# One attention-and-FFN layer kernel, all five engines' instruction orders rewritten: five matrix-inversion and state steps moved from VectorE to GpSimd, one moved back, and one pipeline stage fewer

## The chip, the core and the metric

The kernel runs on one core of one Trainium2 chip. The metric is the device time of one execution in microseconds. Three executions of the kernel before took 1564.3, 1564.7 and 1571.59 us; the median is 1564.7 us. The profiled execution is a fourth one: 1557.99 us, of which 1556.2 us lie between its first and its last instruction (the span), with a mean granted TensorE clock of 0.964 of full speed.

## What is computed

The input is x of shape (8, 1024, 256). The reference is one pre-norm layer with gated delta-rule attention and an FP4-quantised FFN:

```python
x = x + attn(layernorm(x));  x = x + ffn(layernorm(x))
# attn: 16 heads of width 16; q, k l2-normalised; alpha, beta = sigmoid gates
for t in range(1024):                        # S is 16 x 16 for each batch row and head
    S = a_t * (S - b_t * (S k_t) k_t^T) + b_t * v_t k_t^T
    o_t = S q_t
# ffn: every operand of each linear is rounded to FP4 in blocks of 16 with scale max|.|/6
h = silu(fp4(x) @ fp4(w_gate).T) * (fp4(x) @ fp4(w_up).T)     # width 704
y = fp4(h) @ fp4(w_down).T
```

All of it is float32.

## The kernel before

**Tiling.** The 1024 time steps are cut into 64 chunks of 16. A tile has 128 rows: 8 batch rows times 16 steps. Within a chunk the recurrence is solved in closed form: a 16 x 16 gram matrix of the keys (and one of keys with queries) for each batch row and head is brought into "lanes" (one matrix for each of the 128 partitions) by a trip through DRAM, scaled by decays, inverted on VectorE, and sent back through DRAM into the block layout that TensorE needs. Only the 16 x 16 state `S` goes from one chunk to the next.

**Stages of one chunk m.** In program names: load `xa`; layer norm (ScalarE `spread_a`, `normal_a`, GpSimd `rstd_of_a`); TensorE `turn_xn_a`, `project_qk`, `project_vg`; VectorE `turn_kq`, `norm_sums`, `norm_floor`, `norm_guess`; GpSimd `newton_steps` (L538, eleven small instructions that refine a reciprocal square root), `gates`, `pack_scales`; VectorE `to_lanes` (L1525); TensorE `gram_low`, `gram_high`; ScalarE `keep_gram`; SyncE `store_gram` and `load_lane` (L427, L446: through DRAM); VectorE `decay_scan`, `decayed_gram` (L1622), `scaled_gram`, then the inversion `fours_a..d`, `eights_a..d`, `whole_a..d`: pairs of a product (`tensor_tensor`) and a sum over it (`tensor_reduce`), each needing the one before; SyncE `store_ta`, `load_tpa` (L437, L416: back through DRAM, eight DMAs); TensorE `read_low`, `read_high` (read of the old state), VectorE `turn_rd`, `read_scaled`, `residual`; TensorE `solve_low`, `solve_high`; ScalarE `keep_w`; TensorE `attend_*`, `update_*`; VectorE `outputs`, `state`; TensorE `turn_o`, `attention_out`; VectorE `keep_x2`; then the FFN: `spread_c`, `rstd_of_c` (GpSimd, L572), `normal_c`, VectorE `x_max` ... `x_take`, GpSimd `x_out` (L557), TensorE `turn_xq`, `gate_up_0..2`, ScalarE `silu`, VectorE `hidden`, `h_max` ... `h_out`, TensorE `turn_hq`, `down_low`, `down_high`, VectorE `keep_out`, SyncE `store_out`.

**Order.** There is no scheduler at run time. Each engine runs a straight line of instructions that is written out by hand: a `head()` that mixes the first chunks with the quantisation and transposition of the FFN weights, and then `turn(n)` for n = 4 to 68, in which every step of that engine stands once, each for another chunk (`at(n - 3, hidden)` is step `hidden` of chunk n - 3). Engines meet only in semaphore waits; an instruction that waits holds up all that stand behind it on its engine, and a SyncE DMA that waits holds up the DMAs behind it. `turn` is at L486 for SyncE, L611 for GpSimd, L911 for ScalarE, L1258 for TensorE and L1863 for VectorE. The turn of SyncE before is

```python
at(n + 3, load_xa); at(n - 1, load_tpa); at(n + 1, store_gram); at(n - 5, store_out)
at(n, store_ta); at(n - 1, load_xc); at(n + 1, load_lane)
```

`load_lane` stands behind `store_ta`, which waits for the end of the inversion (`whole_d`). Some waits are only written for the first and last eight chunks (`at_an_end`, L388).

Helpers have one line for several steps: L372 is `right_by_k` (in `eights_a` and `whole_a`), L379 is `left_by_k` (in `eights_c` and `whole_c`), L969 is `solve` (also used by `attend_*`), L1304, L1309 and L1313 are `to_grid`, `add_magic` and `take_magic` of both quantisations.

Of the kernel before, what the change touches and what calls it, by code (L numbers as in the profile page):

```python
# [6 lines left out]
I32 = mybir.dt.int32  # L7
# [4 lines left out]
P = 128  # L12
# [43 lines left out]
def build(nc, x, w_proj, gate_bias, w_out, w_gu, w_down, out):  # L56
# [32 lines left out]
    with ExitStack() as ctx:  # L89
# [128 lines left out]
        newton_ready = sem("newton_ready")  # L218
# [40 lines left out]
        gc_ready = sem("gc_ready")  # L259
        update_half = sem("update_half")  # L260
        updated = sem("updated")
        state_ready = sem("state_ready")
        aw_half = sem("aw_half")
# [17 lines left out]
        xq_turned = sem("xq_turned")  # L281
        gu0_ready = sem("gu0_ready")
# [22 lines left out]
        w_loaded = sem("w_loaded")  # L305
        gu_a_mag = sem("gu_a_mag")
# [3 lines left out]
        gu_b_inverted = sem("gu_b_inverted")  # L310
        gu_b_scaled = sem("gu_b_scaled")
        gu_b_added = sem("gu_b_added")
        down_w_mag = sem("down_w_mag")
        down_w_quantised = sem("down_w_quantised")
        gu_w1_turned = sem("gu_w1_turned")
        gu_w1_kept = sem("gu_w1_kept")
# [3 lines left out]
        gu_w3_kept = sem("gu_w3_kept")  # L320
        gu_w4_kept = sem("gu_w4_kept")
        gu_w5_turned = sem("gu_w5_turned")
        gu_w5_kept = sem("gu_w5_kept")
        gu_w6_turned = sem("gu_w6_turned")
        gu_w6_kept = sem("gu_w6_kept")
        gu_w7_turned = sem("gu_w7_turned")
        down_w0_turned = sem("down_w0_turned")
# [64 lines left out]
        def _(sp):  # L392
# [3 lines left out]

            def load_gate_up_a():
                sp.dma_start(w_gu_rows[:, 0:GU_A].rearrange("p (j k) -> p j k", k=D),
                             w_gu[0:GU_A_ROWS].rearrange("(j p) k -> p j k", p=P)).then_inc(wga_loaded, 16)

            def load_gate_up_b():
# [3 lines left out]
            def load_down():  # L405
                sp.dma_start(w_down_rows.rearrange("p (j k) -> p j k", k=F),
                             w_down.rearrange("(j p) k -> p j k", p=P)).then_inc(w_down_loaded, 16)

            def load_out_weights():
                sp.dma_start(woutT[:], w_out.rearrange("(c p) n -> p c n", p=P)).then_inc(w_loaded, 16)  # L410
# [5 lines left out]
            def load_tpa(m):  # L416
                sp.wait_ge(ta_stored, 16 * (m + 1))
                if at_an_end(m):
                    sp.wait_ge(w_half, m)
                    sp.wait_ge(w_done, m)  # L420
# [11 lines left out]
            def store_out(m):  # L432
                if at_an_end(m):
                    sp.wait_ge(out_ready, m + 1)
                sp.dma_start(out[m], outb[:]).then_inc(out_stored, 16)

            def store_ta(m):  # L437
                sp.wait_ge(inverse_ready, m + 1)
                sp.dma_start(ta_dram[m & 1].rearrange("(d x) e -> x d e", d=2), ta[:].rearrange("p k s t -> p (k s t)")).then_inc(ta_stored, 16)

            def load_xc(m):
                if at_an_end(m):
                    sp.wait_ge(x2_ready, m)
# [1507 lines left out]
```

## Time and profile before

| | |
|---|---|
| median of three timed executions | 1564.7 us |
| profiled execution, its span | 1557.99 us, 1556.2 us |
| TensorE matmul busy | 1410.6 us, 91% |
| VectorE busy | 1377.6 us, 89% |
| ScalarE busy | 751.3 us, 48% |
| GpSimd busy | 652.3 us, 42% |
| chain that ended last, by engine | VectorE 49%, DMA 18%, TensorE 14%, issue 10% |
| largest line of that chain | DMA lane<-gram_dram, 16% |

Two engines are near full. The busy shares do not say which of them, or which chain between them, sets the length of a turn. That is read from what each waits for in one turn. Starts of neighbouring instructions on VectorE lie about 0.07 us closer than their durations, because the spans of two instructions in a row overlap by that much.

### The profile page before, as it was taken

The page shows a single profiled execution, that of the slowest core. Times are in us where ns is not written, and L with a number is a line of the kernel's source. Part 1 is how long each engine was busy: PE and PEld are TensorE (multiplying, and loading weights), DVE is VectorE, ACT ScalarE, POOL GpSimd, SP SyncE. Part 2 cuts the span into 40 slices and gives each one's busy share as a digit, 9 for nine tenths or more (in the row PEclk, how much of TensorE's full clock was granted, in tenths as well). Part 3 has the DMA queues.
Part 4 walks back from the last instruction along what each step waited for, and adds up shares of the span by engine and source line. Part 5 has one row for each costly group of instructions (what it writes and reads, how often), then busy time and mean ns, then how long its engine had stood idle before and what let it go on. Part 6 is the DMA issues. An engine that isn't in the chain of part 4 may idle for free.

```text
span 1556.2 us, 97899 instructions
## 1 busy us (share of the span) xinstructions
PE 1410.6 (91%) x44194; PEld 943.2 (61%) x44194; DVE 1377.6 (89%) x3549; ACT 751.3 (48%) x2387; POOL 652.3 (42%) x1740
## 2 busy tenths in 40 slices
PE   4689999999999999999999999998998999999886
PEld 2466666666666666566656656665665666666553
DVE  6889899999999999899989989999889999999953
ACT  4355445545544554454455454454455455444331
POOL 4543534444444444344435335344444444433210
PEclk8689999999999999999999999999999999999998
DMA  4333343243334333323433423432432432332310
GB/s 123 63 65 59 58 78 67 52 79 73 57 69 78 72 54 73 77 53 68 79 58 61 78 61 59 78 75 45 78 73 46 79 76 54 68 78 55 58 30 10
DMA packets 450818, 101.85 MB, mean 65 GB/s; under 512 B 407264, under 2 KB 433504, under 8 KB 450400
## 3 DMA queue, kind: packets, MB, share of 16 engines
q1 hardware_dynamic: 450400, 95.59, 32.3%
q8 instruction: 346, 5.67, 1.5%
q14 instruction: 72, 0.59, 0.1%
HBM read 53.59 MB, written 41.94 MB: 61 GB/s over the span
## 4 chain that ended last, share of the span: by engine, by line
DVE 49%; DMA 18%; PE 14%; issue 10%; SPq 4%; ACT 2%; POOL 2%; DVEq 0%; ACTq 0%; POOLq 0%
DMA lane<-gram_dram 16%; DVE prod L379 5%; PE ps_f L1002 4%; DVE prod L372 4%; DVE S L1635 3%; DVE mid L1331 3%; DVE ta L1337 3%; DVE qh_r L1313 3%; SPq L444 2%; DVE ta L1626 2%; DVE rd L1461 2%; DVE ta L1640 2%; DVE rg L1471 2%; DVE KQ L1523 2%; DVE ss L1518 2%
## 5 line engine op out<-in xcount | busy, mean ns | idle before, releaser
L1002 PE MATMUL ps_f<-wguT,xqT 128*128 128x512 f32 (+1 forms) x768 | 365.0, 599 | 4.5 <-ACT hqT L636 3.7
L541 POOL TENSOR_TENSOR newton<-ss,rn 128x32 f32<-128x32 f32 x192 | 61.6, 321 | 431.1 <-DVE rn L1600 414.1
L1009 PE MATMUL ps_c<-wdT,hqT 128*128 128x256 f32 (+1 forms) x768 | 214.1, 407 | 2.0 <-ACT hqT L636 1.1
L1002 PEld LDWEIGHTS ps_f<-wguT,xqT 128*128 128x128 f32 x768 | 134.1, 194 | 96.8 <-issue 69.6
L1009 PEld LDWEIGHTS ps_c<-wdT,hqT 128*128 128x128 f32 (+1 forms) x768 | 131.3, 190 | 39.6 <-issue 22.7
L969 PEld LDWEIGHTS ps_c<-R,tpa 32*32 32x32 f32 x8192 | 87.0, 107 | 96.3 <-issue 95.8
L989 PE MATMUL ps_c<-KQ,S 32*32 32x32 f32 x8192 | 100.7, 198 | 47.9 <-DVE S L1635 44.1
L785 ACT COPY oxT<-ps_c 128x256 f32<-128x256 f32 x64 | 23.8, 372 | 235.0 <-PE ps_c L943 234.8
L1078 PE MATMUL ps_qk<-wprojT,oxT 128*128 128x512 f32 x256 | 134.8, 650 | 1.8 <-issue 1.2
L969 PE MATMUL ps_c<-R,tpa 32*32 32x16 f32 x8192 | 101.7, 181 | 37.1 <-issue 26.2
L969 PEld LDWEIGHTS ps_tr<-W,tpa 32*32 32x32 f32 x8192 | 81.6, 106 | 84.3 <-issue 83.7
L989 PEld LDWEIGHTS ps_c<-KQ,S 32*32 32x32 f32 x8192 | 86.1, 109 | 75.5 <-DVE S L1635 66.8
L995 PEld LDWEIGHTS ps_c<-KQ,KP 32*32 32x32 f32 x8192 | 84.0, 107 | 64.1 <-issue 57.3
L1626 DVE TENSOR_TENSOR ta<-lane,gam 128x512 f32<-128x512 f32 x64 | 45.1, 705 | 79.1 <-DMA lane<-gram_dram 77.3
L550 POOL TENSOR_SCALAR gate_ab<-half_t 128x32 f32<-128x32 f32 x64 | 43.2, 676 | 155.7 <-ACT half_t L702 155.7
L640 ACT ACTIVATE junk_c<-x 128x256 f32<-128x256 f32 x64 | 26.7, 417 | 162.0 <-DVE x L1455 161.9
L995 PE MATMUL ps_c<-KQ,KP 32*32 32x32 f32 x8192 | 98.7, 196 | 6.7 <-ACT KP L770 5.0
L983 PEld LDWEIGHTS ps_qk<-W,ktm 32*32 32x32 f32 x8192 | 83.3, 105 | 35.2 <-issue 34.1
L559 POOL TENSOR_TENSOR xq<-qx_r,qx_scale 128x256 f32<-128x256 f32 x64 | 40.2, 628 | 144.6 <-DVE qx_r L1313 144.6
L983 PE MATMUL ps_qk<-W,ktm 32*32 32x32 f32 x8192 | 97.9, 194 | 3.1 <-issue 2.8
L379 DVE TENSOR_TENSOR prod<-ta,mid 128x64 f32<-128x64 f32 (+1 forms) x192 | 97.7, 537 | 2.1
L969 PE MATMUL ps_tr<-W,tpa 32*32 32x16 f32 x8192 | 94.3, 181 | 1.0 <-ACT W L738 0.5
(171 smaller groups left out, 3413.0 us busy)
## 6 DMA issues: line engine op xcount, KB each, us to landing
gram_dram<-gram SPq DMA_DIRECT2D x64, 256.0 KB, 3.2
lane<-gram_dram SPq DMA_DIRECT2D x64, 256.0 KB
ta_dram<-ta SPq DMA_DIRECT2D x64, 256.0 KB
tpa<-ta_dram SPq DMA_DIRECT2D x512, 32.0 KB, 2.9
xc<-in_x SPq DMA_DIRECT2D x64, 128.0 KB
xa<-in_x SPq DMA_DIRECT2D x64, 128.0 KB, 4.4
out_dram<-outb SPq DMA_DIRECT2D x64, 128.0 KB
wprojT<-in_w_proj SPq DMA_DIRECT2D x1, 800.0 KB, 4.9
```

The costliest lines, as they stand in the source:

```text
L372: return eng.tensor_tensor(prod[:, m * w ** 3:(m + 1) * w ** 3].rearrange("p (i k j) -> p i k j", i=w, k=w), cells(o, o + w, (ROW, w), (0, ...
L379: return eng.tensor_tensor(prod[:, m * w ** 3:(m + 1) * w ** 3].rearrange("p (i k j) -> p i k j", i=w, k=w), cells(o, o, (ROW, w), (0, w), ...
L541: own.step(nc.gpsimd.tensor_tensor(newton[:], ss[:], rn[:], ALU.mult))
L969: last = nc.tensor.matmul(bank[quad(r), h * DH:(h + 1) * DH], tpa[quad(r), m & 1, h % 2 * H8 + h // 2, which].rearrange("p o t -> p (o t)" ...
L983: last = nc.tensor.matmul(ps_qk[rows, cols], ktm[rows, d, pair], W[rows, pair], start=True, stop=True)
L989: last = nc.tensor.matmul(spread[rows, :, c, d], S[rows, 2 * c + d].rearrange("p o i -> p (o i)"), KQ[rows, m % 3, :, c, d], start=True, s ...
L995: last = nc.tensor.matmul(ps_c1[rows, cols], KP[rows, c, d].rearrange("p o s -> p (o s)"), KQ[rows, m % 3, :, c, d], start=True, stop=True)
L1002: last = nc.tensor.matmul(FFN_BANKS[i][:, 0:hi - lo], xqT[:, c, :], wguT[:, c, lo:hi], start=(c == 0), stop=(c == KC - 1))
L1009: last = nc.tensor.matmul(ps_c1[:, 0:D], hqT[0:w, c, :], wdT[0:w, c, :], start=(c == 0), stop=(c == FC - 1))
L1078: last = nc.tensor.matmul(ps_qk[:], oxT[:, 1, c, :], wprojT[:, c, 0:2 * D], start=(c == 0), stop=(c == KC - 1))
L1313: return nc.vector.scalar_tensor_tensor(q["r"][:, 0:n], q["m"][:, 0:n], MAG_BASE * MAGIC, q["r"][:, 0:n], ALU.add, ALU.subtract, reverse1= ...
L1626: nc.vector.tensor_tensor(by_step, lane[:, m & 1].rearrange("p s (k t) -> p s k t", k=2), gam[:, 1:STEPS + 1].unsqueeze(2).broadcast_to([P ...
```

## The change

Nothing is added to what is computed. Every engine's `turn` and `head` get another order, and:

- `eights_c`, `whole_a`, `whole_c`, `key_ends` and `state_decayed` go from VectorE to GpSimd; `x_out` goes from GpSimd to VectorE. On GpSimd the products are written with `left` and `right` in place of `left_by_k` and `right_by_k` (the same products, walked in another order).
- SyncE issues `load_lane` right behind `store_gram`, and `store_ta` last, behind `store_out` and `load_xc`.
- PSUM banks are dealt out anew: the q/k projection has `ps_c0`, the reads, solves and attends have `ps_qk`, gram and update share `ps_tr`, the decays have `ps_vg`.
- Each FFN step is one turn nearer to the attention, so turns run from 4 to 67.

```diff
         def turn(n):                      # SyncE
             at(n + 3, load_xa)
             at(n - 1, load_tpa)
             at(n + 1, store_gram)
-            at(n - 5, store_out)
+            at(n + 1, load_lane)
+            at(n - 4, store_out)
+            at(n - 1, load_xc)
             at(n, store_ta)
-            at(n - 1, load_xc)
-            at(n + 1, load_lane)
...
+            def whole_a(m):               # GpSimd
+                pool.wait_ge(eights_ready, m + 1)
+                right(nc.gpsimd, 0, 8).then_inc(whole_1, 1)
...
+            def state_decayed(m):
+                pool.wait_ge(gc_ready, m + 1)
+                nc.gpsimd.tensor_tensor(S_old[:].rearrange("p g o i -> p g (o i)"), S[:].rearrange("p g o i -> p g (o i)"),
+                                 over(gcs[:], 2 * DH), ALU.mult).then_inc(s_decayed, 1)
...
         def turn(n):                      # GpSimd
-            at(n + 1, newton_steps)
             at(n + 1, gates)
-            at(n, chunk_decays)
-            at(n - 3, x_out)
             at(n + 1, pack_scales)
-            at(n - 2, rstd_of_c)
+            at(n, eights_c)
+            at(n, whole_a)
+            at(n, key_ends)
+            at(n, whole_c)
             at(n + 3, rstd_of_a)
+            at(n - 1, state_decayed)
+            at(n, chunk_decays)
+            at(n + 2, newton_steps)
+            at(n - 1, rstd_of_c)
...
-            for n in range(4, NT + 5):
+            for n in range(4, NT + 4):
                 turn(n)
```

The new turns of the three other engines, in their order (the number is the offset of the chunk to n):

```
TensorE: gate_up_2 -3, gram_low +1, gate_up_0 -3, solve_low -1, gate_up_1 -3, spread_decays -1,
  solve_high -1, down_low -4, attend_low -1, down_high -4, attend_high -1, project_vg +2, turn_o -1,
  update_high -1, update_low -1, turn_xn_a +3, attention_out -1, read_low 0, project_qk +3,
  read_high 0, turn_xq -2, turn_hq -3, gram_high +2
VectorE: residual -1, fours_b 0, x_scale -2, turn_kq +2, fours_c 0, to_lanes +1, fours_d 0,
  x_inverse -2, eights_a 0, lanes_odd +1, x_grid -2, eights_b 0, norm_sums +2, eights_d 0, v_beta +1,
  whole_b 0, x_add -2, norm_floor +2, to_tokens 0, tokens_odd 0, hidden -3, h_max -3, h_scale -3,
  x_take -2, whole_d 0, h_inverse -3, keep_out -4, outputs -1, h_grid -3, decay_scan +1, x_out -2,
  norm_guess +2, biased +2, state -1, h_add -3, keep_x2 -1, h_take -3, h_out -3, read_scales +1,
  decayed_gram +1, turn_rd 0, scaled_gram +1, ones_diagonal +1, x_max -1, fours_a +1, read_scaled 0
ScalarE: keep_hqT -4, spread_a +3, x_magnitude -2, masked_keys -1, keep_gram +1, silu -3, decays +1,
  keep_w -1, keep_gc -1, normal_a +3, keep_raw +2, keep_oT -1, h_magnitude -3, keep_xnT +3,
  spread_c -1, key_decays +1, keep_kp +2, keep_xqT -2, normal_c -1, half_tanh +2, squares +3
```

## Rows read from the trace of the kernel before

**Rows 1.** Stretches: length, busy us of PE, PEld, DVE, ACT, POOL; PEclk; DMA share, GB/s.
```profile
0.00:134.00 134.00, 94.79 (x2923) 62.24 (x2924) 110.40 (x256) 64.07 (x191) 63.09 (x168) 0.82 0.36 80
134.00:1464.00 1330.00, 1246.62 (x40046) 838.75 (x40045) 1217.39 (x3186) 663.68 (x2129) 581.99 (x1556) 0.98 0.35 67
842.57:864.61 22.04, 21.23 (x692) 14.32 (x691) 21.15 (x57) 11.71 (x37) 11.03 (x28) 1.00 0.35 66
```

**Rows 2.** The chain of waits, 860 to 866 us: start, us, what.
```profile
860.52 0.55 SPq L439
...
861.11 0.59 SPq L444
...
861.75 4.36 DMA lane<-gram_dram
```

**Rows 3.** Who waited for whom, whole span: total us, times, longest us.
```profile
DVE ta L1626 <- DMA lane<-gram_dram: 77.3, 56, 2.8
...
PE ps_c L989 <- DVE S L1635: 44.1, 49, 2.4
PE ps_c L969 <- issue: 26.2, 35, 1.6
```

**Rows 4.** TensorE in order of time: start, us, instruction, count, idle before.
```profile
831.26 1.98 PE L1002 MATMUL ps_f<-wguT,xqT 128*128 128x512 f32 x4
...
836.60 0.73 PE L969 MATMUL ps_tr<-W,tpa 32*32 32x16 f32 x64
...
839.39 1.56 PE L1009 MATMUL ps_c<-wdT,hqT 128*128 128x256 f32 x6
```

**Rows 5.** VectorE groups by shape, 400 to 1372 us: busy us, mean ns.
```profile
L379 DVE TENSOR_TENSOR prod<-ta,mid 128x512 f32<-128x512 f32 x43 | 46.4, 1079 | 0.0
L372 DVE TENSOR_TENSOR prod<-ta 128x512 f32<-128x512 f32 x43 | 43.5, 1013 | 0.0
...
L1485 DVE TENSOR_TENSOR S_old<-S,gcs 128x512 f32<-128x512 f32 x42 | 30.9, 735 | 0.0
...
L379 DVE TENSOR_TENSOR prod<-ta,mid 128x64 f32<-128x64 f32 x84 | 18.9, 266 | 1.5
...
L1561 DVE TENSOR_TENSOR kt<-raw,tok 128x256 f32<-128x256 f32 x43 | 17.8, 415 | 0.0
```

**Rows 6.** GpSimd group of x_out, 400 to 1372 us.
```profile
L559 POOL TENSOR_TENSOR xq<-qx_r,qx_scale 128x256 f32<-128x256 f32 x42 | 26.2, 623 | 64.5 <-DVE qx_r L1313 64.5
```

**Rows 7.** GpSimd in time: pack_scales' first, rstd_of_c's and Newton's first and last.
```profile
850.71 0.30 POOL L533 TENSOR_TENSOR pack<-gate_ab,pm 128x64 f32<-128x64 f32 x1
...
853.06 0.18 POOL L522 TENSOR_TENSOR ln_c<-ln_c,inv_d 128x1 f32<-128x1 f32 x1
...
854.24 0.25 POOL L525 TENSOR_TENSOR ln_c<-ln_c 128x1 f32<-128x1 f32 x1
...
863.27 0.25 POOL L541 TENSOR_TENSOR newton<-ss,rn 128x32 f32<-128x32 f32 x1 [7.09 <-DVE rn L1600]
...
867.75 0.60 POOL L546 TENSOR_SCALAR newton<-newton 128x32 f32<-128x32 f32 x1
```

**Rows 8.** VectorE in time: first and last of 19 instructions without a wait between.
```profile
843.69 0.69 DVE L1626 TENSOR_TENSOR ta<-lane,gam 128x512 f32<-128x512 f32 x1 [0.40 <-DMA lane<-gram_dram]
...
850.31 0.70 DVE L1461 STREAM_TRANSPOSE rd<-ps_c 128x512 f32<-128x512 f32 x1
```

**Rows 9.** GpSimd's x_out beside a VectorE instruction with two inputs in SBUF.
```profile
96.45 0.70 DVE L1481 TENSOR_TENSOR R<-vb,rg 128x256 f32<-128x256 f32 x1
...
95.91 0.97 POOL L559 TENSOR_TENSOR xq<-qx_r,qx_scale 128x256 f32<-128x256 f32 x1
```

**Rows 10.** SyncE's issues in time, and the page's row of the eight loads.
```profile
858.08 0.94 SPq L435 DMA_DIRECT2D out_dram<-outb  x1
...
862.96 5.55 SPq L424 DMA_DIRECT2D tpa<-ta_dram  x8
...
tpa<-ta_dram SPq DMA_DIRECT2D x512, 32.0 KB, 2.9
```

More of the change, by code:

```diff
@@ L1743, in head @@
-                eights_b(1)
-                turn_kq(3)
-                to_lanes(2)
-                eights_c(1)
-                norm_sums(3)
-                gu_a_scale()
-                eights_d(1)
-                whole_a(1)
-                norm_floor(3)
-                whole_b(1)
-                key_ends(1)
-                lanes_odd(2)
-                gu_a_inverse()
-                state_decayed(0)
-                whole_c(1)
-                decay_scan(2)
-                whole_d(1)
@@ L1760, in head @@
[L1760 to L1771 removed]
+                eights_b(1)
+                norm_sums(3)
+                eights_d(1)
+                lanes_odd(2)
+                turn_kq(3)
@@ new lines, in head @@
+                down_w_scale()
+                v_beta(2)
+                whole_b(1)
+                gu_a_add()
+                whole_d(1)
+                decay_scan(2)
+                gu_b_inverse()
+                outputs(0)
+                norm_floor(3)
+                norm_guess(3)
+                read_scales(2)
+                gu_b_grid()
+                down_w_inverse()
+                decayed_gram(2)
+                scaled_gram(2)
+                ones_diagonal(2)
+                state(0)
@@ L1854, in head @@
                 h_grid(0)
-                state(2)
-                decayed_gram(4)
-                scaled_gram(4)
-                biased(5)
+                fours_a(4)
+                keep_x2(2)
                 h_add(0)
-                ones_diagonal(4)
+                h_take(0)
+                h_out(0)
+                x_max(2)
+                turn_rd(3)
+                read_scaled(3)
                 read_scales(4)
             def turn(n):
-                at(n - 4, h_take)
-                at(n, fours_a)
@@ L1903, in turn @@
                 at(n - 3, h_grid)
                 at(n + 1, decay_scan)
+                at(n - 2, x_out)
+                at(n + 2, norm_guess)
+                at(n + 2, biased)
+                at(n - 1, state)
+                at(n - 3, h_add)
+                at(n - 1, keep_x2)
+                at(n - 3, h_take)
+                at(n - 3, h_out)
+                at(n + 1, read_scales)
                 at(n + 1, decayed_gram)
-                at(n - 1, state)
+                at(n, turn_rd)
```

1396 lines of the change are left out of this document (689 added, 707 removed).

## The prediction

> **What bounds the kernel now.** I read the stretches first [rows 1], then the chain of waits, then who waits for whom, and last single turns engine by engine. From the fifth `decay_scan` after the start (133.9 us) to the last (1464.0 us) lie 58 turns in 1330 us, 22.93 us a turn. In it TensorE is busy 21.49 us and VectorE 20.99 us [rows 1]: neither fills the turn, so something between them does. One turn without accidents took 22.04 us, with TensorE busy 21.23 and VectorE 21.15 at a granted clock of 1.00, the 2.4 GHz level. The chain shows the link [rows 2]: when the inversion ends, SyncE issues `store_ta` (0.55 us), then `load_xc` (0.59), and only then `load_lane`, which takes 4.36 us until VectorE can start `decayed_gram` of the next chunk. That is 5.7 us of transfers behind the inversion, and from `decayed_gram` (843.69 us) to the end of the inversion (860.5) VectorE works 16.8 us without a gap: together 22.5 us, about the turn. VectorE has some 4 us of other work for these 5.7 us and waits for the rest: 77.3 us in 56 turns [rows 3]. TensorE in turn waits for the new state 44.1 us [rows 3].
>
> The remaining 0.4 us a turn (22.93 against 22.5) are turns in which TensorE stops with no releaser ("issue", 26.2 us in 35 turns before the solves alone, some 0.5 us a turn) [rows 3] or runs slow afterwards: its busy time of 21.49 against 21.23 in the clean turn is 0.26 us of lower granted clock.
>
> **The lane transfer.** The new SyncE order issues `load_lane` directly behind `store_gram`, before `store_out` and `store_ta`. Its wait is then only for the gram. In the new order `keep_gram` ends about 5 us into TensorE's turn, the store and the load need some 4 + 5 us, and `decayed_gram` is wanted near 19 us. The 5.7 us link is gone, and with it the 77.3 us of waits. What is late next is one of three: TensorE itself, a loop over VectorE and GpSimd, or SyncE's loop.
>
> **VectorE's work.** Removed: `whole_c` 1.079, `whole_a` 1.013, `state_decayed` 0.735, `key_ends` 0.415, `eights_c` 2 x 0.266 us [rows 5], 3.77 us; less 0.07 us overlap for each of six instructions, 3.35. Added: `x_out`, as a 256-wide product like `key_ends`, 0.34. So 21.15 - 3.35 + 0.34 = 18.1 us a turn. VectorE is no longer the bound by its work alone.
>
> **TensorE's work.** Same matmuls in other banks: 21.2 us a turn, a floor if it never waits. The stalls without releaser come where 64-matmul groups stand side by side (gram, solve); the new order puts a wide matmul between nearly all of them (only the two updates touch). I cannot price that from this trace: 0 to 0.5 us a turn. With all of the stalls and the slow clock kept, 22.0; with none, 21.2.
>
> **GpSimd's work.** The added steps are not in this trace as GpSimd instructions. 64 elements take 0.30 us [rows 7] and 256 take 0.623 [rows 6], 1.7 ns an element, so 512 elements are estimated at 1.06 us. `eights_c` 0.6, `key_ends` 0.6. Bounds for a 512-wide product: 0.62 (the 256-wide row) to 1.6 (1.06 times 1.08/0.7, the ratio by which VectorE is slower in the products of the inversion than in plain ones of that size). I take 1.06, since the `pack` row also has a scattered pattern. GpSimd's 10.0 us a turn [rows 1] become about 14; not a bound as a sum. But it now sits in a loop.
>
> **The loop over both.** Start at `norm_guess` (chunk n + 2). Newton's eleven instructions took 5.1 us (863.27 to 868.35), then `rstd_of_c` 1.4 (853.06 to 854.49) [rows 7], `normal_c` 0.6, handoffs 0.2: `x_max` can start 7.3 us after the guess. Between the two VectorE has `biased`, `state`, `h_add`, `keep_x2`, `h_take`, `h_out`, `read_scales`, `decayed_gram`, `turn_rd`, `scaled_gram` and a memset. The stretch of 19 instructions from 843.69 to the end of `turn_rd` (7.25 us by starts) [rows 8] holds these and four 256-wide ones and three tiny ones (1.6 us): so 5.65 us. `x_max` waits 1.6 us, and `read_scaled` and `residual` stand behind it, with TensorE's solves behind those. Further waits in the loop: `to_lanes` wants `pack_scales`, which can only start after `rstd_of_c`, `normal_c` and `half_tanh` of the turn before, and took 2.35 us (850.71 to 853.06) [rows 7]: 0.6 us; `eights_d` wants `eights_c` from GpSimd with only `norm_sums` between: 0.1; `whole_b` wants `whole_a` (1.06 + 0.1) with only `v_beta` (0.34) between: 0.85. `whole_c` is covered by `hidden` and `h_max`. Sum: 18.1 + 1.6 + 0.6 + 0.1 + 0.85 = 21.3 us without any quarrel over memory ports. Lower bound 18.95, if only `whole_b` waits as counted and GpSimd is early everywhere else; upper bound 21.3 plus what a slower GpSimd product adds (rival 3).
>
> **The port.** When `x_out` on GpSimd ran beside VectorE, it took 0.97 in place of 0.62 us, and the `residual` that began in it took 0.70 in place of 0.41 [rows 9]: each held the other up. The Trainium skill, "SBUF — State Buffer", section "Who interferes with whom", says that a VectorE instruction with two SBUF inputs and a GpSimd instruction that reads SBUF exclude each other for the whole instruction, the later one waiting. By that rule all long steps now on GpSimd can stop VectorE, which speaks against this change; it is the second rival. For the forecast I take 0.5 us a turn: `state_decayed` (1.06) meets `h_grid` and `decay_scan` half of the time; bounds 0 and 2.8. The loop becomes 21.8.
>
> **SyncE's loop.** `store_ta` is now issued behind `store_out` and `load_xc`, and `store_out` waits for `keep_out`. From `solve_low`: TensorE to the end of `down_high`, 2 x 0.66 solves, 1.9 `gate_up_1`, 0.3, two down halves of 1.5 and 1.7, one attend 0.66 [rows 4], 7.4; `keep_out` 0.4; `store_out` 0.94; `load_xc` 0.59; from `store_ta` to the first `load_tpa` 2.44; eight issues 5.55; landing 2.9 [rows 2, 10]: 20.2 us. Hidden, 1 to 1.5 us from being felt.
>
> **Sum.** TensorE 21.2 to 22.0, the loop 21.8. A turn ends with the later of the two and both have accidents, so I take 22.1 us. 58 turns x (22.93 - 22.1) = 48 us. The start: VectorE is busy 110.4 of 134 us there [rows 1] and loses 3.3 us for each of five chunks, but the weights' quantisation stays: 6 us (0 to 17). The end: `turn_hq` of chunk 61 is a turn earlier: 4 us (0 to 6); one turn fewer is otherwise no gain, since it was empty but for the last store. So the profiled 1558 us become 1500. The median stands 6.7 us above the profiled execution: 1507 us.
>
> **Rivals.**
>
> 1. *TensorE alone is the bound.* The port costs nothing and the stalls go with the spaced groups: 21.3 us a turn. 58 x 1.63 + 10 = 105 us: 1460. For it: both loops then lie at or under 21.3. Against: 0.5 us of stalls a turn have no known cause.
> 2. *The port (slower).* GpSimd's added steps hold VectorE for as long as they last, outside of where VectorE waits for them anyway: `key_ends`, `whole_c`, `state_decayed`, 0.6 + 2 x 1.06 = 2.8 us. The loop is 21.3 + 2.8 = 24.1 us: 58 x 1.17 - 10 = 58 us slower, 1623. It decides from 1.8 us a turn on. For it: [rows 9]. Against: `key_ends` and `whole_c` fall beside `hidden` and `h_max`, which have one input in SBUF.
> 3. *GpSimd is slow at these patterns.* At 1.6 us for `whole_a` and `whole_c` the loop gains 0.5 + 0.2 us: 22.5 and accidents 0.1, 22.6 a turn: 58 x 0.33 + 10 = 29 us: 1536.
> 4. *SyncE's loop.* If `store_out` and the loads land 2.5 us later than the rows say, the wait on `lane` is only exchanged for one on `tpa`: 22.9 a turn, 10 us from the ends: 1555; without these, no change.
>
> **Chances.** Forecast 0.42, rival 1 0.18, rival 2 0.14, rival 3 0.16, rival 4 0.10. Half a per cent, 8 us, is what a measurement of this kernel can tell from none. Faster: forecast, rivals 1, 3 and half of 4, 0.81; the same: half of 4, 0.05; slower: 0.14. The likeliest's own range is 1485 to 1525. The range that I give, 1455 to 1570, leaves out most of rival 2 and a little beyond rival 1.
>
> **What would show it.** In the profile after: no row of VectorE waiting for `lane`; VectorE busy near 18 us a turn, near 19 if the port stretches it; GpSimd's 512-wide products at 1.06 us or at 1.6; VectorE idle before `whole_b` for `prod` (0.85 a turn), before `x_max` for `xn_c` (up to 1.6) and before `to_lanes` for `pack` (0.6); TensorE's wait for `S` gone, its "issue" stalls fewer. The port shows in `h_grid`, `decay_scan` and `x_out` longer than 0.93, 0.72 and 0.41 us while a GpSimd product runs. The prediction is wrong if a turn is above 22.9 us, or if VectorE waits for something not in this list.

## The result, and the profile after

The changed kernel took 1546.28 us (median of four executions, 1544.21 to 1550.75); the kernel before took 1567.33 us beside it. The ratio is 0.9868, 95% interval 0.9831 to 0.9904. So it is 1.3% faster, about a third of what was forecast. The profiled execution spans 1543.2 us where the one of before spans 1556.2.

The stretches of the kernel after, in the columns of [rows 1]: the start, the 58 turns, the end, and one turn without accidents.

```profile
0.00:139.00 139.00, 95.85 (x2946) 63.54 (x2948) 99.81 (x231) 63.98 (x192) 80.38 (x192) 0.82 0.33 76
138.80:1453.80 1315.00, 1232.86 (x39975) 823.93 (x39962) 1084.84 (x2898) 677.27 (x2130) 852.79 (x1849) 0.99 0.34 68
1453.80:1543.20 89.40, 67.36 (x1320) 43.34 (x1320) 48.21 (x102) 23.58 (x66) 9.72 (x20) 0.83 0.13 28
910.05:932.42 22.37, 21.17 (x709) 14.30 (x709) 18.75 (x51) 11.79 (x38) 14.88 (x33) 1.00 0.37 76
```

From the fifth `decay_scan` after the start (139.0 us) to the last (1454.5) a turn takes 22.68 us, where it was 22.93: 58 x 0.25 = 15 us. The start is 5 us longer (139.0 against 133.9), the end 3.5 us shorter. VectorE's work fell to 18.75 us a turn, and GpSimd's grew to 14.88.

The page's shares of the chain that ended last. GpSimd, 2% of it in the kernel before, now holds a third of it, and the DMA's 18% is 2%:

```profile
PE 37%; POOL 34%; DVE 12%; issue 8%; ACT 6%; DMA 2%; SPq 1%; POOLq 0%; ACTq 0%; DVEq 0%
```

Who waited for whom in the kernel after, in the columns of [rows 3]:

```profile
DVE qx_amax L1336 <- ACT xn_c L841: 60.0, 47, 2.3
DVE mid L1376 <- POOL prod L361: 57.8, 62, 2.5
DVE rd L1667 <- PE ps_qk L1031: 40.7, 46, 1.9
DVE S L1629 <- PE ps_tr L1025: 30.5, 41, 1.9
DVE packT L1486 <- POOL pack L546: 26.0, 61, 3.5
...
PE ps_qk L1031 <- issue: 36.6, 41, 1.7
PE ps_tr L1025 <- issue: 29.8, 29, 2.1
```

VectorE's wait for `lane` has gone from 77.3 us to one of 0.8 us, and TensorE's wait for `S` from 44.1 us to 1.2. In their place VectorE waits for `xn_c` (over the 58 turns 0.93 us a turn, up to 1.6 was forecast), for `whole_a`'s product (0.91, forecast 0.85) and for `pack` (0.36, forecast 0.6), the three waits that the prediction named. It also waits for TensorE, in `turn_rd` (L1667, 0.67 us a turn) and in `state` (L1629, 0.45), which the prediction's list does not have. TensorE's own stops without releaser have grown: over the 58 turns they are 1.10 us a turn, and were 0.50.

The chain of waits through one turn (start, us, what) closes on itself in 22.37 us, from one `decay_scan` (L1603) to the next:

```profile
910.36 0.72 DVE gam L1603
911.09 0.32 DVE xq L1609
911.40 0.10 DVE rn L1614
911.57 0.26 POOL newton L584
...
917.21 0.22 POOL newton L589
...
918.78 0.60 ACT xn_c L841
...
919.89 0.77 POOL pack L530
...
922.21 0.35 DVE packT L1486
...
924.88 1.14 POOL prod L361
...
928.27 1.09 POOL prod L367
...
930.87 1.00 POOL S_old L575
931.88 0.83 POOL gcm L579
932.73 0.72 DVE gam L1603
```

Newton's steps take 5.86 us here (911.57 to 917.43). Behind `whole_c` the chain stays on GpSimd: `rstd_of_a`, `state_decayed` (S_old), `chunk_decays` (gcm), and `decay_scan` waits for the last.

TensorE over the same turn needs just as long: 21.17 us busy, and one stop of 1.20 us (start, us, instruction, count, idle before):

```profile
912.55 0.70 PE L1031 MATMUL ps_qk<-KQ,S 32*32 32x32 f32 x59
914.45 0.25 PE L1031 MATMUL ps_qk<-KQ,S 32*32 32x32 f32 x5 [1.20 <-issue]
```

21.17 + 1.20 = 22.37: two bounds of one length.

### The profile page after: what moved, and what is told of

It is laid out like the page before. It is cut to its first block, busy times and chain, and to the rows that moved or that the text cites. A ratio compares the mean times of both kernels' runs of the same rounds, so it can differ in the third digit from the quotient of the medians.

```text
span 1543.2 us, 97724 instructions
## 1 busy us (share of the span) xinstructions
PE 1395.9 (90%) x44194; PEld 930.6 (60%) x44194; DVE 1232.8 (80%) x3229; ACT 764.8 (50%) x2387; POOL 942.7 (61%) x2060
## 3 DMA queue, kind: packets, MB, share of 16 engines
q8 instruction: 346, 5.67, 1.5%
## 4 chain that ended last, share of the span: by engine, by line
PE 37%; POOL 34%; DVE 12%; issue 8%; ACT 6%; DMA 2%; SPq 1%; POOLq 0%; ACTq 0%; DVEq 0%
PE ps_f L1044 9%; PE ps_c L1051 6%; PE ps_qk L1011 5%; POOL newton L585 3%; POOL newton L584 3%; POOL newton L587 3%; PE ps_c L1193 3%; POOL prod L361 3%; POOL prod L367 2%; PE ps_qk L1031 2%; PE ps_tr L1025 2%; POOL pack L530 2%; PE ps_tr L1037 2%; POOL S_old L575 2%; POOL rn L588 2%
## 5 line engine op out<-in xcount | busy, mean ns | idle before, releaser
L367 POOL TENSOR_TENSOR prod<-ta,mid 128x64 f32<-128x64 f32 (+1 forms) x192 | 112.6, 604 | 114.8 <-DVE mid L1376 114.7
L1051 PEld LDWEIGHTS ps_c<-wdT,hqT 128*128 128x128 f32 (+1 forms) x768 | 131.5, 190 | 39.4 <-issue 22.5
L1031 PEld LDWEIGHTS ps_qk<-KQ,S 32*32 32x32 f32 x8192 | 88.7, 108 | 110.2 <-issue 90.5
L1031 PE MATMUL ps_qk<-KQ,S 32*32 32x32 f32 x8192 | 107.4, 196 | 38.6 <-issue 36.6
L1193 PE MATMUL ps_c<-wprojT,oxT 128*128 128x512 f32 x256 | 134.2, 649 | 4.3 <-issue 2.8
L1025 PE MATMUL ps_tr<-W,ktm 32*32 32x32 f32 x8192 | 95.5, 196 | 29.8 <-issue 29.8
L1037 PEld LDWEIGHTS ps_tr<-KQ,KP 32*32 32x32 f32 x8192 | 84.6, 106 | 60.6 <-issue 52.3
L1037 PE MATMUL ps_tr<-KQ,KP 32*32 32x32 f32 x8192 | 99.9, 195 | 12.9 <-ACT KP L830 6.8
L1025 PEld LDWEIGHTS ps_tr<-W,ktm 32*32 32x32 f32 x8192 | 84.1, 106 | 45.6 <-issue 44.8
L1011 PE MATMUL ps_qk<-W,tpa 32*32 32x16 f32 x8192 | 95.2, 181 | 5.2 <-issue 4.1
L1011 PE MATMUL ps_qk<-R,tpa 32*32 32x16 f32 x8192 | 93.3, 180 | 4.2 <-DMA tpa<-ta_dram 3.2
```

The source lines that it names most:

```text
L367: return eng.tensor_tensor(products(m, w), cells(o, o, (ROW, w), (1, w), (0, w)), y.unsqueeze(1).broadcast_to([P, w, w, w]), ALU.mult)
L1011: last = nc.tensor.matmul(bank[quad(r), h * DH:(h + 1) * DH], tpa[quad(r), m & 1, h % 2 * H8 + h // 2, which].rearrange("p o t -> p (o t)" ...
L1025: last = nc.tensor.matmul(ps_tr[rows, cols], ktm[rows, d, pair], W[rows, pair], start=True, stop=True)
L1031: last = nc.tensor.matmul(spread[rows, :, c, d], S[rows, 2 * c + d].rearrange("p o i -> p (o i)"), KQ[rows, m % 3, :, c, d], start=True, s ...
L1037: last = nc.tensor.matmul(ps_tr[rows, cols], KP[rows, c, d].rearrange("p o s -> p (o s)"), KQ[rows, m % 3, :, c, d], start=True, stop=True)
L1051: last = nc.tensor.matmul(ps_c1[:, 0:D], hqT[0:w, c, :], wdT[0:w, c, :], start=(c == 0), stop=(c == FC - 1))
```

## The experiments

Each table gives the time beside that of the kernel before in the same job. The kernel before takes 1566 us in some jobs and 1586 to 1591 in others, the changed one 1546.28, 1546.39 and 1547.54 in three. So the change saves 21 us in the first job and 40 and 38 us in the other two, and the same kernel's ratio is 0.987 in one and 0.975 in the others. Ratios are compared only between jobs in which the kernel before took about as long (e1 to e4 stand beside 1566 us, all others beside 1586 to 1591). Across that border the times of kernels made from the changed one are compared. The turn is read from the one profiled execution, which can lie off the median (by 14 us in e5).

### What made the gain

| | this / before, us | ratio, 95% | us a turn |
|---|---|---|---|
| e5, line alone | 1553.63 / 1590.73 | 0.9774 (0.9727 to 0.982) | 22.69 |
| e9, the change | 1546.39 / 1586.6 | 0.9748 (0.9723 to 0.9774) | 22.75 |
| e10, change without the line | 1554.48 / 1586.6 | 0.9803 (0.9773 to 0.9832) | 22.81 |
| e11, offload alone | 1570.75 / 1586.6 | 0.986 (0.9808 to 0.9912) | |
| e13, line alone | 1550.11 / 1585.82 | 0.9766 (0.9729 to 0.9804) | 22.77 |
| e14, line and offload | 1555.27 / 1585.82 | 0.9801 (0.9763 to 0.9839) | 22.88 |
| e15, the change | 1547.54 / 1585.82 | 0.9752 (0.9712 to 0.9791) | 22.72 |
| e16, line, in place | 1526.97 / 1590.8 | 0.9616 (0.957 to 0.9661) | 22.52 |
| e17, e16 and offload | 1520.8 / 1590.8 | 0.96 (0.9527 to 0.9672) | 22.29 |

**e5 and e13.** The kernel before, with one line of SyncE's turn moved:

```diff
             at(n + 1, store_gram)
+            at(n + 1, load_lane)
             at(n - 5, store_out)
             at(n, store_ta)
             at(n - 1, load_xc)
-            at(n + 1, load_lane)
```

> The kernel before with one line moved: in SyncE's turn load_lane stands right behind store_gram, as in the changed kernel; all else as before. Claim of the prediction: the link inversion, store_ta, load_xc, load_lane is what holds the turn at 22.5 us. With the line moved, load_lane waits only for the stored gram. In the trace of before the gram is stored at 857.7 us + 3.2 = 860.9 and load_lane was issued at 861.75: it comes 0.8 us earlier, but store_ta is pushed behind this wait by as much. If the link holds the turn, it falls by 0.4 to 0.8 us: 0.965 to 0.985 of before. If the order on SyncE does nothing without the work moved to GpSimd, it stays within 0.5%.

> The kernel before with load_lane right behind store_gram, as e5, now in one job with the change. Theory (the link over DRAM was most of what the change took away, and the offload pays for itself only in part): 1548 to 1560 us, above the change by 0 to 10 us. Rival (the transfer line explains all of the gain and the rest of the change nothing): the same as e15 within 3 us. Other rival (it was the job that made e5 look good): a ratio above 0.99 to the kernel before.

The one line gives 0.977 in both jobs. e15, the whole change beside e13, is 2.6 us faster than it, with overlapping intervals: for the time, the rest of the change was worth next to nothing. What stands in the way of more is one row of e13's waits; the lane row is gone, and this stands in its place:

```profile
DVE ta L1626 <- DMA ta_dram<-ta: 63.3, 57, 2.7
```

`decayed_gram` (L1626) writes `ta`, which `store_ta` of the chunk before must have read. That is a second link over the end of the inversion. In the kernel before, the wait for `lane` ended last and hid it.

**e9 and e15** are the change unedited, for comparison.

> The changed kernel itself, unedited, as the yardstick for the three beside it on the same chip. Where the kernel before ran at 1590.7 us (job of e5 to e8) its turn hung on a chain of DRAM transfers; the changed kernel has no such wait in its chain, so where the kernel before takes 1590 this one should still take 1540 to 1550 (0.97), and where before takes 1565, 0.987. If the chip made all kernels slower alike, the ratio stays 0.987 everywhere.

> The change, unedited, for comparison on the same chip. 1546 us whatever the chip, as in two jobs before (1546.28 and 1546.39); its ratio to the kernel before between 0.97 and 0.99.

**e10.** The change with SyncE's old order (`store_out`, `store_ta`, `load_xc`, `load_lane`).

> The changed kernel with SyncE's turn in the order of before: store_out, store_ta, load_xc, load_lane. In the changed kernel VectorE has ten us of work between the end of the inversion and decayed_gram, so the 5.7 us of transfers behind the inversion should be hidden and tpa comes a little earlier. Theory now (the turn is held by TensorE with its stalls and by the loop over GpSimd): equal to e9 within 0.5%. The prediction's view (the early load_lane is what took the link away): 77 us of waits for lane come back, 1 to 3% slower than e9.

It loses 8 us against e9, and VectorE's waits for `lane` stay small, at 6.2 us where the change has 0.8:

```profile
DVE mid L1376 <- POOL prod L361: 57.6, 62, 2.5
DVE rd L1667 <- PE ps_qk L1031: 41.6, 42, 2.2
DVE qx_amax L1336 <- ACT xn_c L841: 40.0, 37, 1.9
...
DVE ta L1660 <- DMA lane<-gram_dram: 6.2, 12, 1.4
```

VectorE's new order puts over 7 us of other work between `whole_d` and `decayed_gram`, and that hides nearly all of the old transfer too. The link was cut twice over: by the line alone (e5, e13) or by the new order of VectorE with the moved work (e10). Of e10's 8 us some 5 are these waits at most; its stops of TensorE are 1.39 us a turn against e9's 1.23, and how the two share the loss is open.

**e11 and e14.** In the kernel before `eights_c`, `whole_a` and `whole_c` go to GpSimd in every turn, and the other steps keep their order; e14 has e13's line besides.

```diff
         def turn(n):                      # VectorE
...
-            at(n, eights_c)
...
-            at(n, whole_a)
...
-            at(n, whole_c)
         def turn(n):                      # GpSimd
...
             at(n - 3, x_out)
             at(n + 1, pack_scales)
+            at(n, eights_c)
             at(n - 2, rstd_of_c)
+            at(n, whole_a)
+            at(n, whole_c)
```

> The kernel before with only the products moved: eights_c, whole_a and whole_c in the turns run on GpSimd, all orders as before. VectorE loses 2.6 us of work a turn. But the inversion stays one chain: each product takes as long on GpSimd (1.13 and 1.13 for 1.01 and 1.08, 0.56 for 0.53) plus two handoffs, and VectorE, whose next steps stand in the old order, has little to do beside it, while the transfers behind it stay in the loop. Theory: the turn grows by 0.3 to 1.5 us, 1.01 to 1.06 of before. Rival (VectorE's load was the bound): the turn falls by 1 us or more, 0.96.

> The kernel before with load_lane right behind store_gram, and with eights_c, whole_a and whole_c on GpSimd, the orders otherwise as they were. e11 (the offload without the line) waited 1.5 us a turn for lane. If the two add up (VectorE loses 2.6 us of work and the lane link is gone), 1535 to 1550 us. If the offload only moves waits (VectorE waits for whole_a and whole_c with nothing put between, 1.1 us each, which is what it saved in work), the same as e13 within 4 us. Slower than e13 by over 8 us if GpSimd's products are late because Newton's steps stand ahead of them.

e14 is 5.2 us slower than e13, and the intervals overlap. The three products were 2.6 us of VectorE's work a turn, but its busy time falls by only 1.2 (20.98 to 19.76), and it waits 0.70 us a turn for `eights_c`. Most of the difference is one instruction, `norm_floor` (L1587), which comes while `whole_c` runs on GpSimd:

```profile
925.28 1.24 POOL L367 TENSOR_TENSOR prod<-ta,mid 128x512 f32<-128x512 f32 x1 [1.16 <-DVE mid L1347]
```

```profile
925.45 1.10 DVE L1587 TENSOR_SCALAR ss<-ss 128x32 f32<-128x32 f32 x1
```

It has one input in SBUF, takes 0.17 us in e13, and here ends with GpSimd's product: 1.10 us in each of the 57 turns that the trace has it in, and as long in e11 and e17. `whole_d` would have waited for `whole_c` anyway, so this costs less than it looks. e11 missed its expectation: it came out 1.4% faster than the kernel before where 1 to 6% slower was expected, and why is not settled. (Its profiled execution was its slowest, 1577.56 us, so the table has no turn for it.)

**e16 and e17.** e13 and e14 with the second link cut as well: `decayed_gram` writes back into `lane`, and `scaled_gram`, two steps later, is the first to write `ta`.

```diff
             def load_lane(m):
...
-                    sp.wait_ge(gram_decayed, m)
+                    sp.wait_ge(gram_scaled, m)
...
             def decayed_gram(m):
-                dve.wait_ge(ta_stored, 16 * m)
...
-                nc.vector.tensor_tensor(by_step, lane[:, m & 1]...
+                nc.vector.tensor_tensor(lane[:, m & 1]..., lane[:, m & 1]...
...
             def scaled_gram(m):
+                dve.wait_ge(ta_stored, 16 * m)
...
-                nc.vector.tensor_tensor(by_step, by_step, ...
+                nc.vector.tensor_tensor(by_step, lane[:, m & 1]...
...
         def turn(n):                      # VectorE
-            at(n + 1, scaled_gram)
             at(n + 2, biased)
             at(n - 2, x_grid)
+            at(n + 1, scaled_gram)
```

> e13 (the kernel before, load_lane right behind store_gram), and decayed_gram writes its product back into lane in place of ta; scaled_gram reads it there, writes ta, and stands behind biased and x_grid. So only scaled_gram waits for store_ta to have read ta. Theory (that wait is the old orders' next bound, VectorE 21 us busy is close behind): the wait of 1.06 us a turn goes, the turn falls from 22.77 to 22.2 to 22.5 us, 1520 to 1537 us, and the old orders beat the change. Rival (TensorE's stalls and its own work are the bound at 22.7): within 5 us of 1550, with TensorE's or the hidden step's waits grown by what the ta wait lost.

> e16 with eights_c, whole_a and whole_c on GpSimd as in e14. e14 was 5 us slower than e13 while both waited for ta. If VectorE's work is the bound of e16, the offload cannot help more than 0.3 us a turn, since VectorE waits for the products with little put between: within 8 us of e16. If it is slower than e16 by more than that, the offload costs more in waits than it saves in work in the old orders.

e16's first waits of VectorE:

```profile
DVE hid L1580 <- PE ps_f L1002: 64.0, 37, 9.4
DVE lane L1625 <- DMA lane<-gram_dram: 20.0, 24, 2.0
```

The `ta` wait of 63.3 us is down to one of 0.4, and the old orders with these edits are faster than the change: 0.9616 against its 0.9748 and 0.9752, intervals apart, though in another job. e17 is not distinguishable from e16.

### Where the rest went

| | this / before, us | ratio, 95% | us a turn | TensorE stops a turn, us |
|---|---|---|---|---|
| e1, guess early | 1531.72 / 1566.14 | 0.977 (0.9731 to 0.9809) | 22.43 | 1.22 |
| e2, project_vg split | 1541.88 / 1566.14 | 0.9831 (0.9796 to 0.9866) | 22.56 | 0.75 |
| e3, both | 1517.5 / 1566.14 | 0.9681 (0.9648 to 0.9713) | 22.22 | 0.67 |
| e4, one Newton step | 1526.24 / 1566.14 | 0.973 (0.9693 to 0.9766) | 22.51 | 1.23 |
| e6, one input | 1539.31 / 1590.73 | 0.9678 (0.9641 to 0.9715) | 22.45 | 1.28 |
| e7, down in three | 1517.61 / 1590.73 | 0.9538 (0.9509 to 0.9568) | 22.18 | 0.49 |
| e8, groups touch | 1604.24 / 1590.73 | 1.0075 (1.0043 to 1.0107) | 23.71 | 1.43 |
| e12, down between | 1500.87 / 1586.6 | 0.9451 (0.9426 to 0.9475) | 21.90 | 0.39 |
| e18, e12 again | 1507.59 / 1590.8 | 0.9488 (0.9453 to 0.9524) | 21.96 | 0.47 |

All are edits of the changed kernel.

**e1 to e3** take one of the two bounds each, and then both.

```diff
         def turn(n):                      # VectorE (e1, e3)
             at(n, tokens_odd)
+            at(n + 2, norm_guess)
...
-            at(n + 2, norm_guess)
         def turn(n):                      # TensorE (e2, e3)
-            at(n + 2, project_vg)
+            at(n + 2, project_vg_a)       # its first matmul
             at(n - 1, turn_o)
             at(n - 1, update_high)
+            at(n + 2, project_vg_b)       # its second
             at(n - 1, update_low)
```

> The changed kernel with one line of VectorE's turn moved: norm_guess stands right behind tokens_odd and no longer behind decay_scan and x_out. Theory 1 (the loop over GpSimd and VectorE holds the turn: in the turn from 910.4 us the chain runs pack, eights_c, whole_a, key_ends, whole_c, rstd_of_a, state_decayed, chunk_decays on GpSimd, then decay_scan, x_out, norm_guess on VectorE, then Newton): Newton can start when chunk_decays ends, 1.2 us earlier, so the turn falls from 22.67 by up to 1.2 us, until TensorE holds it; the time falls to 0.945 to 0.975 of before. Theory 2 (TensorE holds the turn by itself: 21.26 us busy and 1.08 us of stalls without a releaser, 0.25 us of waits): at most those 0.25 us go, 0.975 to 0.987 of before.

> The changed kernel with the two matmuls of project_vg taken apart: one stays in its place, the other stands between update_high and update_low, so that these two groups of 64 small matmuls no longer touch. Theory 2 (TensorE's stalls without releaser come from instructions that arrive late where small matmuls stand dense, and they are on the path): stalls fall from 1.08 us a turn to about 0.6, and the turn by as much: 0.97 of before. Theory 1 (the loop over GpSimd holds): the stalls fall, the turn stays within 0.1 us: 0.982 to 0.990 of before.

> Both edits together. If the loop and TensorE are at the same length (each 22.4 us in the turn read), each edit alone gives little and both give more than their sum: turn about 21.9 us, 0.955 of before. If one of the two theories holds alone, this is the better of the two single edits and no more.

Against the 1546.3 us of the change, the loop alone gives 14.6 us (0.25 us a turn), the stops alone 4.4 us (0.12), and both together 28.8 us (0.47): more than the sum, as with two bounds of about one length. In e1 TensorE hardly waits for another engine any more (0.01 us a turn, 0.30 in the change), so what is left of its turn is its work and its stops. e1's 0.977 lies just inside the range expected if TensorE alone holds the turn, e2's 0.983 in the one expected if the loop does. The expectation had 1.2 us a turn at most for e1's edit, and 21.9 us and 0.955 for e3: both came out smaller, because TensorE with its stops stands right behind the loop.

**e4.** `NEWTON_STEPS` is 1: the reciprocal square roots are rougher, and Newton takes 0.9 us a turn, where it took 5.6.

> The changed kernel with one Newton step in place of three: eight of eleven small GpSimd instructions of the loop are left out (the reciprocal square root is rougher, the rest is as it was). Theory 1: Newton's 5.6 us become some 1.2, the loop falls to about 18.5 us, and the turn becomes TensorE's own: 22.3 us if its stalls stay (0.973 of before), 21.3 if they go. Theory 2: the same 22.3. This run shows TensorE's length without the loop; the stalls in its trace say whether they belong to TensorE alone.

The turn is 22.51 us, though TensorE waits for other engines for only 0.02 us of it. What TensorE waited for:

```profile
PE ps_qk L1031 <- issue: 49.1, 47, 2.4
PE ps_tr L1025 <- issue: 24.0, 25, 1.5
```

So TensorE with its stops is a bound of 22.5 us by itself.

**e6.** `h_add`, `h_take` and `h_out` become transposes with one input, of the same length (0.89 to 0.91 us against 0.88 to 0.91); the FFN's numbers are lost.

```diff
             def h_add(m):
-                add_magic(qh, F).then_inc(h_added, 1)
+                nc.vector.transpose(qh["r"][:, 0:F], qh["m"][:, 0:F]).then_inc(h_added, 1)
```

> The changed kernel in which three VectorE products of the FFN quantisation (h_add, h_take, h_out, two inputs in SBUF each, 704 wide) are replaced by 32x32 block transposes of the same width with one input; the FFN's numbers are garbage by that, the work and the waits are the same. They are what VectorE does while Newton's eleven instructions run on GpSimd (5.64 us a turn there, 3.5 us in the very first chunk). Theory of the port (a VectorE instruction with two SBUF inputs and a GpSimd instruction keep each other out): Newton falls to 3.5 to 4.2 us, the loop by 1.4 to 2, and the turn to what TensorE allows, 22.4 to 22.5 us (0.972 to 0.98 of before). Rival: Newton is long for another reason; it stays above 5.3 us and the turn at 22.7.

GpSimd in order of time in the change (`newton_steps`' third and fifth to seventh instruction), VectorE beside it (`h_add`, `h_take`, `h_out` and `decayed_gram`), and GpSimd in e6:

```profile
912.25 1.00 POOL L587 TENSOR_SCALAR newton<-newton 128x32 f32<-128x32 f32 x1
...
913.66 0.78 POOL L584 TENSOR_TENSOR newton<-ss,rn 128x32 f32<-128x32 f32 x1
914.52 0.85 POOL L585 TENSOR_TENSOR newton<-newton,rn 128x32 f32<-128x32 f32 x1
915.45 0.67 POOL L587 TENSOR_SCALAR newton<-newton 128x32 f32<-128x32 f32 x1
```

```profile
912.29 0.88 DVE L1354 SCALAR_TENSOR_TENSOR qh_r<-qh_m,qh_r 128x704 f32<-128x704 f32 x1
...
913.42 0.91 DVE L1358 SCALAR_TENSOR_TENSOR qh_r<-qh_m,qh_r 128x704 f32<-128x704 f32 x1
914.36 0.89 DVE L1647 TENSOR_TENSOR hid<-qh_r,qh_scale 128x704 f32<-128x704 f32 x1
...
915.37 0.68 DVE L1660 TENSOR_TENSOR ta<-lane,gam 128x512 f32<-128x512 f32 x1
```

```profile
929.32 0.22 POOL L587 TENSOR_SCALAR newton<-newton 128x32 f32<-128x32 f32 x1
...
929.95 0.25 POOL L584 TENSOR_TENSOR newton<-ss,rn 128x32 f32<-128x32 f32 x1
930.28 0.25 POOL L585 TENSOR_TENSOR newton<-newton,rn 128x32 f32<-128x32 f32 x1
930.62 0.22 POOL L587 TENSOR_SCALAR newton<-newton 128x32 f32<-128x32 f32 x1
```

Newton's eleven instructions take 5.64 us a turn on the mean in the change and 3.48 in e6. Each of the four long ones ends about 0.1 us behind a VectorE instruction with two inputs in SBUF: three behind the 0.9 us ones, the fourth behind `decayed_gram`, which Newton reaches only because the others delayed it. The Trainium skill, "SBUF — State Buffer", section "Who interferes with whom", describes this: such an instruction and a GpSimd instruction that reads SBUF contend, and one with at most one SBUF input, outside the modes in which VectorE takes both ports, does not. The trace agrees, with 2.16 us a turn. e14's `norm_floor` shows that one input alone does not make an instruction safe.

**e7, e8, e12, e18** order TensorE's groups of 64 small matmuls.

```diff
         def turn(n):                      # TensorE, e12 (and e18)
             at(n - 1, attend_low)
-            at(n - 4, down_high)
+            at(n - 4, down_mid)
             at(n - 1, attend_high)
             at(n + 2, project_vg)
             at(n - 1, turn_o)
             at(n - 1, update_high)
+            at(n - 4, down_high)
             at(n - 1, update_low)
```

`down` has three parts there. e12 also has e1's edit, `keep_out` behind `x_out`, and `store_ta` ahead of `store_out`, with a wait of `keep_x2` for `keep_out` that this order needs. e7 has e1's edit, the last part of `down` ahead of `update_high`, and `turn_o` and `project_vg` between the updates. e8 has e1's edit and lets `attend_high`, `update_high` and `update_low` touch, with `project_vg` ahead and `turn_o` behind.

> The kernel of e1 (norm_guess early) with TensorE's turn evened out: the six matmul pairs of down stand in three parts of two (between solve_high and attend_low, attend_low and attend_high, attend_high and update_high), and turn_o with the whole project_vg stands between update_high and update_low. The least work between two groups of 64 small matmuls grows from 0 us (after), or 0.55 (e3), to 1.1 us. If the stalls come from groups that stand too close, they fall below the 0.67 us a turn of e3, to 0.3 to 0.5, and the turn to 21.8 to 22.1: 0.955 to 0.965 of before. If only the two updates mattered, it equals e3 (0.968).

> The opposite of e2: the kernel of e1 with project_vg ahead of attend_high and turn_o behind the updates, so that attend_high, update_high and update_low (384 instructions with their weight loads in 2 us) stand in a row. Same work, same loop. If dense small matmuls cause the stalls, they grow from 1.22 us a turn to about 2, and the turn from 22.43 to 23.0 or more: 0.99 to 1.01 of before. If stalls are an effect of waits elsewhere, they stay at 1.2 and the time at 0.977.

> The kernel of e7 with the last part of down between update_high and update_low, project_vg and turn_o between attend_high and update_high, keep_out behind x_out on VectorE so that outputs no longer waits for down, and store_ta ahead of store_out. In e7 TensorE waited 0.2 us a turn for o_tok and stalled 0.49; here the first should be gone and the gaps between small groups are 1.1 us or more everywhere. TensorE is the bound: turn 21.9 to 22.1 (e7: 22.18), 1505 to 1513 us. If the floor is TensorE's 21.5 us busy and the stalls move elsewhere, it equals e7.

> e12 unedited: 1501 us whatever the chip, since like the change it does not hang on the DRAM transfers; ratio to the kernel before 0.945 to 0.96.

Three groups side by side cost e8 1.27 us a turn against e1. Only 0.21 us of that is longer stops, where about 0.8 was expected. 0.83 us is TensorE's busy time (22.00 a turn against 21.17): the granted clock stands at the 1.2 GHz level for 95.6 us of e8's 58 turns and for 6.8 us of e1's. 0.21 us is a wait of `attention_out` for `oxT`. e7 is by time no faster than e3 (1517.6 and 1517.5 us): its stops are down from 0.67 to 0.49 us a turn, and TensorE waits 0.2 us more for others. With the groups spread apart and that wait gone, e12's stops are 0.39 us a turn, and it is the fastest kernel of the study in both its jobs, though e18 took 6.7 us longer than e12 where the same 1501 us were expected.

**Where the stops stand.** Stretches from one stop to the next, first before, then after, in the columns of [rows 1]. The count of TensorE's matmuls and of its weight loads are the numbers behind x:

```profile
807.84:834.37 26.53, 25.67 (x766) 16.19 (x767) 22.76 (x60) 12.80 (x41) 12.38 (x31) 0.94 0.30 58
834.37:853.89 19.52, 18.72 (x639) 13.13 (x638) 18.28 (x47) 10.30 (x33) 10.12 (x23) 1.00 0.41 79
```

```profile
889.53:914.43 24.90, 23.30 (x767) 15.90 (x766) 21.55 (x56) 12.94 (x42) 17.16 (x36) 1.00 0.38 77
914.43:957.00 42.57, 40.33 (x1278) 26.59 (x1279) 34.69 (x95) 22.41 (x70) 27.93 (x61) 1.00 0.33 63
```

The sums are 1533, 1277, 1533 and 2557: 6, 5, 6 and 10 times 256, each short by 3. This holds far beyond these rows. Counted off in blocks of 256 TensorE instructions, 1535 of the 1539 stops without releaser in all 20 traces stand at the same three neighbouring places of the block. The page has 346 instruction transfers of 5.67 MB in all, 16.4 KB each, 64 bytes for each of 256 instructions:

```profile
q8 instruction: 346, 5.67, 1.5%
```

The Trainium skill, "Runtime: NRT & Kernel Launch", section "Instruction fetch mechanics", has instructions fetched in such blocks, and calls the cost mostly hidden. The trace agrees with the blocks, and only in part with hidden: most boundaries cost nothing, but 71 of some 313 in the 58 turns of the change cost 0.2 to 2.1 us each.

What ends a stop can be read from the times of these transfers. A trace has 346 boundaries and 346 transfers, one for each. Of the 85 stops of the change and the 51 of the kernel before, each ends 1.2 to 1.7 us behind the end of such a transfer, and no boundary of either is passed sooner than 1.2 us behind the end of its own. So TensorE stops where it has run through a block before the next one has come. Blocks run through in under 3.0 us (stop left out) are 52 of 345 before, 84 in the change and 28 in e12, and 36, 63 and 21 of them end in a stop; of the longer ones 15 of 293, 22 of 261 and 44 of 317. The dense small groups are what makes a block short. No run took the fetch away, so this rests on the times and on the runs that spaced the groups.

## Why the prediction was off

The direction and the mechanism of the gain held, the size did not: 1507 was forecast and 1546.3 measured, inside the range. Of the profiled span 58 us were to go, and 13 went. 33 us are missing from the turns (22.1 forecast, 22.68 measured), 11 from the start, under 1 from the end. Its own sign of being wrong came too: VectorE waits for TensorE in `turn_rd` and `state`, which was not in its list. That the gain is 38 to 40 us in two other jobs is no merit of the forecast, since the kernel before is what was slower there.

- *The lane transfer* is right. Its wait is gone, and e5 and e13 show that this carries the gain: 0.977 by one line. Two things were not seen. The new order of VectorE hides the transfer nearly as well without the line (e10). And the same instruction waits for `ta` too: in the change that wait is hidden as well, so it is no part of the miss, but it kept the line alone from giving what e16 gives, 0.96.
- *VectorE's work*, 18.1 us forecast, 18.75 in the clean turn. `h_grid` is 0.3 of the difference: it takes 1.26 us there (median 1.233), and took 0.932. Of the three places where the port was to show, `decay_scan` (0.725) and `x_out` (0.400) show nothing.
- *GpSimd's products* are right: 1.126 us for `whole_a`, 1.127 for `whole_c` and 1.05 for `state_decayed`, against 1.06. Rival 3 (1.6) falls. GpSimd's sum, 14 forecast, is 14.9.
- *The loop over both engines* was placed right and mis-sized: 21.3 and 0.5 for the port, against 22.37. Two terms of it failed. **Newton's steps** were taken at the 5.1 us of [rows 7] and took 5.86 in that turn. The step took a duration that was itself stretched (4.89 on the mean of the kernel before; 3.48 in e6, where the contention is gone) and did not ask what stands beside it in the new order: three 0.9 us instructions with two SBUF inputs. And **a link was missed**: `decay_scan` waits for `chunk_decays`, which now stands behind `state_decayed` on GpSimd. VectorE would be ready at about 932.3 us with `h_grid` at its old length, and `gcm` ends at 932.7.
- *TensorE's stalls*, the term of 0 to 0.5 us a turn, is the step that failed in sign. They were to shrink, as wide matmuls stand between the groups: 0 to 0.5 us a turn. They grew from 0.50 to 1.10. The one place where groups touch, the two updates, and the groups of the reads shortly behind them hold nearly all of it (66.4 us in the two rows of the result). e2, which spaces only the updates, brings it to 0.75, and e7 and e12, which space the other groups too, to 0.49 and 0.39. e4 shows that TensorE with these stops alone holds the turn at 22.5, above the 22.0 that the step gave as TensorE's upper end.
- *SyncE's loop* was hidden, as forecast; rival 4 falls.
- *The start* was to save 6 us and costs 5. VectorE's busy time there did fall by 11 us (110.4 to 99.8), and TensorE's stayed (94.8 to 95.9); which order in the head loses the time is open. *The end*: 4 forecast, 3.5 found.
- Rival 1 falls: a turn of TensorE without stops is 21.2 us, but none of the runs came nearer than 21.9. Rival 2 had the right mechanism mostly at the wrong place: in the new order the long products hold VectorE up only in `h_grid`, while VectorE holds up Newton's small instructions for 2.2 us a turn, too little and too well overlapped to make the kernel slower. In the old orders rival 2's place is right too: there `whole_c` holds `norm_floor` for 0.93 us (e14).

## What to carry to other kernels

When a wait is about to go, list every semaphore that the same instruction waits for, and what each would allow: the next one may end a few tenths of a microsecond behind, and two small edits that cut both can beat a rewritten schedule. Where several bounds lie within half a microsecond, edits show their worth only together. Read the duration of a small instruction in a trace against what stood beside it, and keep runs of small matmuls apart: a block of 256 TensorE instructions that was run through in under 3 us ended in a stop in 63 of 84 cases in the change.

## What the runs showed of the hardware

- TensorE stops, without waiting for another engine, at the boundaries of blocks of 256 of its instructions (1535 of 1539 stops in 20 traces). In the kernels before and after each such stop ends 1.2 to 1.7 us behind the end of a 16.4 KB instruction transfer, and no boundary is passed sooner than 1.2 us behind its own. Spacing the dense small matmuls cuts the stops from 1.10 to 0.39 us a turn.
- A GpSimd instruction of 0.22 us takes up to 1.01 us when it meets a VectorE instruction of 0.9 us with two SBUF inputs.
- A VectorE `tensor_scalar` of 0.17 us with one SBUF input takes 1.10 us when it begins beside a GpSimd product of 1.24 us (e11, e14, e17).
- With three groups of 64 small matmuls side by side, TensorE ran 95.6 us of 58 turns at the 1.2 GHz level (e8), and 6.8 us with the groups apart (e1).
- The kernel before changes its time from job to job (1566 to 1591 us), the changed one hardly does (1546.3 to 1547.5). The round trip through DRAM, on the path of the one and off that of the other, may be the reason. That is not shown: the kernel before has a trace from one job only, and its granted clock is lower in the slow jobs too (0.946 to 0.959 against 0.955 to 0.965).
